# A graph layer on one core: ten edge buffers, a two-step loop body, source indices loaded step by step, nodes on 128 partitions

## The chip, the core and the metric

The kernel runs on one core of a Trainium2 chip. The metric is the device time of one execution in microseconds (us). A core has five engines with an instruction queue each: TensorE (PE, whose weight loads are listed as PEld), VectorE (DVE), ScalarE (ACT), GpSimd (POOL) and SyncE (SP), which here only issues DMAs. They meet through semaphores, and wait for them in the order of their own queue. DMA engines move data between memory and the on-chip buffers.

## The reference

There are 12,500 nodes of 64 features and E = 212,500 edges of 64 features. `src` and `dst` are the two nodes of an edge, and the edges are sorted by `dst`.

```python
h = jnp.maximum(_layernorm(x), 0.0)
msg_in = jnp.concatenate([h[src], edge_attr_64], axis=1)          # E x 128
msg = jax.nn.relu(msg_in @ W_pre + b_pre)                         # E x 128
z_sum = segment_sum(msg, dst);  deg = segment_sum(1, dst)
z = z_sum / jnp.maximum(deg, 1.0)[:, None]
g = jax.nn.relu(z @ W_up + b_up) + h
out = x + jnp.where(deg[:, None] > 0, g, h)
```

The expensive part is `h[src]`: one row of 256 bytes, picked by index, for each edge.

## The kernel before

**Chunks and steps.** The edges are taken in 415 chunks of 512 (128 partitions, J = 4 edges each) and a tail of 20 edges. U = 5 chunks are a step, and there are STEPS = 83. For a chunk n:

- SP loads its edge features into the right half of a buffer `comb[u]` (`load_edges`, L280-283).
- POOL gathers the source rows into the left half by four indirect DMAs of 128 rows each (`gather`, L383-389).
- PE turns the chunk (`turn`, L572-577), ACT copies the turned chunk out of PSUM (`chunk`, L483-493), PE multiplies it by W_pre (`multiply`, L579-584), and DVE takes the maximum with the negated bias (`message`, L812-816).
- DVE makes a one-hot matrix of `dst` relative to the chunk's first node (`one_hot`, L806-810); PE multiplies it with the messages (`sum_window`, L586-594), and DVE adds the result to the accumulator at the chunk's window (`add_window`, L818-831).

PE's order is turn(n), multiply(n-1), sum_window(n-2). DVE's is one_hot(n), message(n-1), add_window(n-2).

**Buffers.** There are five `comb` buffers. So both the edge load (L302-304) and the gather of chunk n (L402-404) wait until chunk n-5 is turned. POOL waits as well for ACT, which copies the four index columns of that chunk into `src_idx[u]` (L488).

**Outputs.** From step 3 on, each step finishes 150 nodes: ACT stages their sums (L496-498), PE projects them (L597-602), DVE makes the result (`finish`, L851-854), SP loads two parts for it and stores it (L314-320). SP's queue has these in one order with the edge loads: in step i it loads the edges of chunk 0, waits for the result of the step before and stores it, loads the edges of chunks 1 and 2, waits until that store has landed, loads the parts, and then the edges of chunks 3 and 4 (`loop_step`, L322-330).

**The start.** All indices of `src` and `dst` are loaded as 83 rows, one a step (L268 and L278). PE turns both into columns, ACT and DVE copy them out (L473 and L800). The first node of each chunk comes in one DMA of 415 single numbers (L271). The node table h is made in four pieces of 25 nodes on each of 125 partitions: DVE takes statistics (L731-735), ACT the root, and both normalize (L447-452 and L738-745); SP then stores the piece to `h_table` (L307-312). Gathers from `h_table` can only begin when all four are stored (L399). So the first RAW = 3 steps, 15 chunks, gather raw rows of x, and DVE normalizes them in place (`batch_statistics` and `batch_normalize`, L748-768). POOL gathers step 0 with indices of a small DMA (`first_src`, L262); for step 1 it waits for the turned columns (L394) and for turned chunks (L397).

**The middle and the end.** Between the two halves of the loop PE waits for DVE, which checks whether all edges lie in their windows (L900-917). After the loop come the tail and 2 x 250 nodes (EXTRA).

Of the kernel before, what the change touches and what calls it, by code (L numbers as in the profile page):

```python
# [5 lines left out]

def gnn_kernel(nc, x, src, dst, edge, W_pre, b_pre, W_up, b_up, out):  # L30
    f32, bf16, i32 = mybir.dt.float32, mybir.dt.bfloat16, mybir.dt.int32
# [17 lines left out]
    assert STEPS * U == CHUNKS and STEPS <= P and 0 < TAIL <= P and F == P  # L49


    NP = 125
    NK = N // NP
    PIECES = 4
    KA = [22, 22, 22, 14]
    KP = NK // PIECES
    assert NP * NK == N and PIECES * KP == NK

# [9 lines left out]

    FP = 75
    FIN = 2 * FP  # L70
    LAG = 3

    RAW = LAG
    BATCHES = [(n, min(n + 2, RAW * U)) for n in range(0, RAW * U, 2)]
    LOOP_FIN = STEPS - LAG

    HEAD = 1280
    ZERO_PAST = HEAD + 4096  # L80
    MIDDLE = STEPS // 2
    ZERO0 = 7
    ZEROINGS = [(row, first + k * (ACCW - first) // parts, first + (k + 1) * (ACCW - first) // parts)
                for row, first, parts in ((0, HEAD, 5), (1, ZERO_PAST, 3)) for k in range(parts)]
    assert ZERO0 + len(ZEROINGS) <= LAG * U
    EXTRA = (N - LOOP_FIN * FIN) // (2 * NP)
    G_FIN = N // (2 * NP)
    assert LOOP_FIN * FIN + EXTRA * 2 * NP == N and G_FIN * 2 * NP == N
    C = D + 1

    src_steps = src[0:TAIL0].rearrange("(i e) -> i e", i=STEPS)
    dst_steps = dst[0:TAIL0].rearrange("(i e) -> i e", i=STEPS)
    edge_chunks = edge[0:TAIL0, :].rearrange("(c p j) f -> c p j f", p=P, j=J)
    x_nodes = x.rearrange("(p k) f -> p k f", k=NK)

    h_table = nc.dram_tensor("h_table", [N, D], f32)
    h_table_nodes = h_table.rearrange("(p k) f -> p k f", k=NK)

    with ExitStack() as ctx:
# [6 lines left out]

# [3 lines left out]
        eps, eps_root = sb("eps", [P, 1]), sb("eps_root", [P, 1])  # L110
# [8 lines left out]

        x_area = sb("x_area", [P, NK * D])  # L120
        x_sb = x_area[0:NP, :].rearrange("p (k f) -> p k f", k=NK)
        stats = sb("stats", [NP, NK, 6])
        m_sum = sb("m_sum", [NP, NK])
        m_dif = sb("m_dif", [NP, NK])
        var = sb("var", [NP, NK])
        rstd = sb("rstd", [NP, NK])
        shift = sb("shift", [NP, NK])

        EROWS = RAW * U * J
        e_stats = sb("e_stats", [P, EROWS, 6])  # L130
        e_sum, e_dif, e_var, e_rstd = (sb(f"e_{name}", [P, EROWS]) for name in ("sum", "dif", "var", "rstd"))
        zeros = sb("zeros", [P, 1])
        h_nodes = sb("h_nodes", [NP, NK, D])
        base_f = sb("base_f", [STEPS, U])


        acc = sb("acc", [P, 2, ACCW])

        IDX = U * CHUNK
# [57 lines left out]
        ps_cnt, ps_bias = bank[7], bank[7]  # L199
        ps_g = bank[6]  # L200
        ps_f = bank[7]
        more_ps = [bank[7], bank[1]]
        src_banks, dst_banks = bank[0:4], bank[4:8]


# [792 lines left out]
```

## Time and profile before

| | |
|---|---|
| median of 3 runs | 2278.15 us (2277.98 to 2280.39) |
| profiled execution, span | 2684.0 us |
| profiled execution, its own time | not listed |
| granted TensorE clock, mean | 0.705 |
| busy: PE, PEld, POOL, DVE, ACT | 56%, 53%, 63%, 36%, 14% |
| HBM traffic | 127 MB, 47 GB/s |

The profiled execution takes 406 us more than the median of the others. "Busy" counts an instruction from its start to its end as the profiler has it; POOL is busy with a gather while it writes the descriptors, and the data comes later. A group of instructions has its line, its engine, what it writes and reads, how many there were, their total and mean time, and the idle time of the engine before them with what ended it.

### The profile page before, as it was taken

Reading aid. Unit: us, or ns where it says so; the run is one execution under the profiler, and the core shown is the slowest. Engines: PE = TensorE matmul, PEld = TensorE weight load, DVE = VectorE, ACT = ScalarE, POOL = GpSimd, SP = SyncE. Lnnn points to the kernel's source line nnn. Section 1 sums busy time; section 2 is a strip of 40 time slices with the busy share of each in tenths; the row PEclk is TensorE's granted clock in tenths of the full one; section 3 lists DMA queues with packets and bytes.
Section 4 is the critical chain, followed back from the end, with each engine's and each line's share of the span. In section 5 each row is a group of like instructions: output and inputs, shape, how many; then the busy total and the mean of one; then the engine's idle time right before and its main releaser. Section 6 shows DMA issues by size and latency. Waiting matters only on the chain.

```text
span 2684.0 us, 36139 instructions
## 1 busy us (share of the span) xinstructions
PE 1492.6 (56%) x9009; PEld 1412.8 (53%) x9009; DVE 966.0 (36%) x2800; ACT 366.5 (14%) x1011; POOL 1689.9 (63%) x1669
## 2 busy tenths in 40 slices
PE   0455565655555655555646555555555655655656
PEld 0455554555554655555645555555555545645545
DVE  2543333333333333333333333333333333333334
ACT  3331111111111111111111111111111111111111
POOL 3466666666666666666656666666666666666663
PEclk9776676676677677767666677776776676677667
DMA  1322121212122211112212121122221111221111
GB/s 57 103 53 45 44 53 44 46 44 45 44 49 47 48 44 44 44 44 47 49 40 49 44 44 44 44 47 46 48 46 44 44 44 45 50 50 44 44 45 40
DMA packets 316544, 127.02 MB, mean 47 GB/s; under 512 B 288537, under 2 KB 288803, under 8 KB 316363
## 3 DMA queue, kind: packets, MB, share of 16 engines
q1 hardware_dynamic: 263376, 72.35, 11.5%
q0 software_dynamic: 53152, 54.51, 9.2%
q8 instruction: 5, 0.08, 0.0%
q14 instruction: 11, 0.08, 0.0%
HBM read 120.31 MB, written 6.40 MB: 47 GB/s over the span
## 4 chain that ended last, share of the span: by engine, by line
another core or an unknown queue 30%; PE 29%; issue 19%; DVE 9%; DVEq 4%; DMA 4%; SPq 4%; ACT 1%; ACTq 0%
PE bank L582 12%; PE bank L592 10%; PE bank L576 6%; DVEq L820 3%; DVE deg_win L826 3%; DMA comb<-in_edge_attr_dram 2%; DMA acc<-in_dst_dram 2%; DVE acc L829 1%; SPq L273 1%; SPq L281 1%; DVE msg L815 1%; ACT comb_t L492 1%; DVE x_area L844 1%; PE bank L600 1%
## 5 line engine op out<-in xcount | busy, mean ns | idle before, releaser
L386 POOL DMA_INDIRECT comb<-h_table,src_idx x1600 | 1626.5, 1017 | 878.2 <-issue 481.7
L592 PE MATMUL bank<-onehot,msg 128*128 128x64 f32 x3320 | 621.5, 352 | 696.0 <-DVE acc L829 440.7
L592 PEld LDWEIGHTS bank<-onehot,msg 128*128 128x128 f32 x3320 | 597.3, 270 | 732.2 <-issue 644.9
L582 PE MATMUL bank<-w_pre,comb_t 128*128 128x128 f32 x3320 | 624.0, 348 | 168.4 <-ACT comb_t L492 100.4
L815 DVE TENSOR_TENSOR msg<-bank,b_neg 128x512 f32<-128x512 f32 x415 | 286.2, 690 | 1132.8 <-remote 601.9
L582 PEld LDWEIGHTS bank<-w_pre,comb_t 128*128 128x128 f32 x3320 | 572.6, 259 | 196.9 <-ACT comb_t L492 118.4
L576 PE MATMUL bank<-ident,comb 128*128 128x128 f32 x1660 | 348.2, 348 | 256.1 <-DMA comb<-in_edge_attr_dram 225.6
L576 PEld LDWEIGHTS bank<-ident,comb 128*128 128x128 f32 x1660 | 265.2, 197 | 270.1 <-DMA comb<-in_edge_attr_dram 201.9
L488 ACT ACTIVATE src_idx<-src_cols 128x4 int32 x400 | 81.8, 205 | 2184.7 <-remote 1347.3
L826 DVE TENSOR_REDUCE deg_win<-onehot 128x64 f32<-128x256 f32 x415 | 245.4, 591 | 51.3 <-issue 23.0
L829 DVE TENSOR_TENSOR acc<-acc,bank 128x64 f32 x415 | 90.6, 218 | 424.5 <-remote 375.8
L492 ACT ACTIVATE comb_t<-bank 128x512 f32<-128x512 f32 x415 | 240.2, 579 | 11.3 <-remote 10.3
L808 DVE TENSOR_TENSOR onehot<-iota,rel_cols 128x256 f32<-128x256 f32 x415 | 174.8, 421 | 14.1 <-issue 8.5
L831 DVE TENSOR_TENSOR acc<-acc,deg_win 128x64 f32 x415 | 94.6, 228 | 2.7
L386 POOL DMA_INDIRECT comb<-in_x_dram,src_cols x40 | 41.0, 1024 | 77.4 <-PE bank L576 63.6
L600 PE MATMUL bank<-w_up,x_area 128*75 128x65 f32 (+1 forms) x328 | 56.3, 265 | 1.5 <-ACT x_area L498 1.5
L601 PE MATMUL bank<-b_last,x_area 128*75 128x65 f32 (+1 forms) x328 | 55.8, 263 | 0.0
L600 PEld LDWEIGHTS bank<-w_up,x_area 128*75 128x75 f32 (+1 forms) x328 | 44.2, 182 | 1.6 <-issue 1.6
L601 PEld LDWEIGHTS bank<-b_last,x_area 128*75 128x75 f32 (+1 forms) x328 | 43.8, 180 | 0.0
L498 ACT ACTIVATE x_area<-acc 128x300 f32 (+1 forms) x82 | 36.9, 452 | 15.3 <-DVE acc L831 7.0
L565 PE MATMUL bank<-ident,acc 83*128 83x83 f32 x40 | 6.1, 348 | 47.1 <-ACT acc L465 47.1
L565 PEld LDWEIGHTS bank<-ident,acc 83*128 83x128 f32 x40 | 5.6, 227 | 47.3 <-issue 47.1
(92 smaller groups left out, 245.8 us busy)
## 6 DMA issues: line engine op xcount, KB each, us to landing
comb<-in_edge_attr_dram SPq DMA_DIRECT2D x415, 128.0 KB
comb<-h_table,src_idx POOLq DMA_INDIRECT x1600
x_area<-in_x_dram SPq DMA_DIRECT2D x4, 781.2 KB
h_table<-h_nodes SPq DMA_DIRECT2D x4, 781.2 KB
x_area<-in_x_dram SPq DMA_DIRECT2D x80, 37.5 KB
x_area<-h_table SPq DMA_DIRECT2D x80, 37.5 KB
out_dram<-x_area SPq DMA_DIRECT2D x80, 37.5 KB
acc<-in_src_dram SPq DMA_DIRECT2D x1, 830.0 KB
```

Of the source, the lines that this page charges most:

```text
L386: pool.indirect_dma_start(out=comb[u][:, j, 0:D], out_offset=None, in_=table[:, :], in_offset=bass.IndirectOffsetOnAxis(ap=index[:, j:j + ...
L492: act.activation(comb_t[SLOT[u]][:, :, :], ps_t[SLOT[u]][:, :].rearrange("p (j e) -> p j e", j=J), ACT.Copy).then_inc(evacuated, 1)
L576: last = pe.transpose(ps_t[SLOT[u]][:, j * P:(j + 1) * P], comb[u][:, j, :], ident[:, :])
L582: last = pe.matmul(ps_m[SLOT[u]][:, j * F:(j + 1) * F], comb_t[SLOT[u]][:, j, :], w_pre[:, :], start=True, stop=True)
L592: last = pe.matmul(ps_w[:, 0:WIN], msg[SLOT[u]][:, j, :], onehot[u][:, j, :], start=(j == 0), stop=(j == J - 1))
L600: pe.matmul(o, sums[:, 0, q, 0:p], w_up[:, :], start=True, stop=False)
L601: last = pe.matmul(o, sums[:, 1, q, 0:p], b_last[:, :], start=False, stop=True)
L808: dve.tensor_tensor(onehot[u][:, :, :], iota[:, 0:WIN].unsqueeze(1).broadcast_to([P, J, WIN]), rel.unsqueeze(2).broadcast_to([P, J, WIN]), ...
L815: dve.tensor_tensor(msg[SLOT[u]][:, :, :], ps_m[SLOT[u]][:, :].rearrange("p (j f) -> p j f", j=J), b_neg[:, :].unsqueeze(1).broadcast_to([ ...
L826: dve.tensor_reduce(deg_win[:, :], onehot[u][:, :, :].rearrange("p j w -> p w j"), AX.X, ALU.add).then_inc(deg_summed, 1)
L829: dve.tensor_tensor(z, z, ps_w[:, 0:WIN], ALU.add).then_inc(added, 1)
L831: dve.tensor_tensor(deg, deg, deg_win[:, :], ALU.add).then_inc(deg_added, 1)
```

## The change

- There are ten `comb` buffers, and the loop body holds two steps. A gather or an edge load of chunk n waits until chunk n-10 is turned.
- The `src` indices are no longer loaded whole, turned and copied. SP loads one step's indices in the gather's layout into one of two buffers `src_idx[k]`, as soon as the last gather that used the buffer has landed. ACT's copy in each chunk goes.
- The prologue has only RAW = 10 chunks that gather raw rows (with the first two index loads); chunks 10 to 14 gather from `h_table`, after it is stored.
- `dst` is loaded as 80 rows and 3 rows. The first nodes of the chunks are no longer loaded by a DMA of 415 numbers, but turned by PE from the loaded rows.
- The nodes lie on 128 partitions, 97 on each, and 84 nodes are left over in a 98th column. They are normalized in place, in pieces of 24, 24, 24 and 26 columns; ACT takes 17 of each, DVE the rest. DVE's clearing of the accumulator's head is ACT's.
- SP's order in the prologue: first indices, x piece 0, `dst`, x piece 1, second indices, x pieces 2 and 3, and then edges, weights and the small ones.
- The parts, results and their stores have two buffers and semaphores each, so SP does not wait for a store to land, and a store's wait is for a result of some steps before.
- PSUM: two banks each for turned chunks, products and window sums (before: three, three and one). `sum_window` waits for the add before the last one.
- The EXTRA parts are loaded in the prologue of SP's loop and added in the middle.

The core of the diff:

```diff
+    RING = 2 * U
+    RAW = 2 * U
+    PIECES = [(0, 24), (24, 48), (48, 72), (72, NK + 1)]
+    BY_ACT = 17
...
@@ SP
-            sp.dma_start(first_src[:, :, :], src[0:IDX].rearrange("(u p j) -> p u j", u=U, p=P)).then_inc(first_src_in, 16)
+            load_idx(0, 0)
             load_x(0)
-            sp.dma_start(src_f.bitcast(i32), src_steps).then_inc(src_in, 16)
-                sp.dma_start(base_row[:, 0:CHUNKS],
-                             dst[0:TAIL0].rearrange("(a c e) -> a c e", a=1, e=CHUNK)[:, :, 0]).then_inc(base_in, 16)
+            sp.dma_start(dst_f[0:DROWS, :].bitcast(i32), dst_steps[0:DROWS, :]).then_inc(dst_in, 16)
+            sp.dma_start(dst_f[DROWS:STEPS, :].bitcast(i32), dst_steps[DROWS:STEPS, :]).then_inc(dst_in, 16)
+            load_x(1)
+            load_idx(1, 1)
+            load_x(2)
+            load_x(3)
...
+            def load_idx(s, k):
+                sp.dma_start(src_idx[k][:, :, :], src_steps[bass.ds(s, 1), :, :, :].rearrange("i p u j -> (i p) u j")
+                             ).then_inc(idx_in[k], 16)
+            def load_next_idx(s, k, uses):
+                sp.wait_ge(h_in[4 + 5 * k], 16 * J * uses)
+                load_idx(s, k)
+            def load_next_edges(n, k):
+                sp.wait_ge(turned, n - (RING - 1))
+                load_edges(n, k)
...
+            with sp.Fori(2, BODIES) as i:
+                load_next_idx(2 * i + LAG, 1, i + 1)
+                for u in range(U):
+                    load_next_edges(RING * i + (FIRST + u), U + u)
+                store_result(2 * i - 3, 1)
+                load_next_part(2 * i - 1, 1)
+                load_next_idx(2 * i + (LAG + 1), 0, i + 2)
+                for u in range(U):
+                    load_next_edges(RING * i + (FIRST + U + u), u)
+                store_result(2 * i - 2, 0)
+                load_next_part(2 * i, 0)
@@ POOL
-            pool.wait_ge(src_cols_done, 4 + 1)
-            for i in range(1, RAW):
-                for u in range(U):
-                    pool.wait_ge(turned, i * U + (u - U + 1))
-                    gather(u, x, src_cols[:, i, u, :])
-            pool.wait_ge(h_stored, 16 * PIECES)
+            for n in range(RAW):
+                if n % U == 0:
+                    pool.wait_ge(idx_in[n // U], 16)
+                gather(n, x, src_idx[n // U][:, n % U, :])
+            pool.wait_ge(h_stored, 16 * (len(PIECES) + 1))
+            pool.wait_ge(idx_in[0], 32)
+            for n in range(RAW, FIRST):
+                pool.wait_ge(turned, n - (RING - 1))
+                gather(n % RING, h_table, src_idx[0][:, n % U, :])
+            with pool.Fori(0, BODIES) as i:
+                pool.wait_ge(idx_in[1], 16 * i + 32)
                 for u in range(U):
-                    pool.wait_ge(src_idx_set, i * U + (u - RAW * U + 1))
-                    pool.wait_ge(turned, i * U + (u - U + 1))
-                    gather(u, h_table, src_idx[u])
+                    pool.wait_ge(turned, RING * i + (FIRST + u - (RING - 1)))
+                    gather(U + u, h_table, src_idx[1][:, u, :])
...
@@ ACT
-            act.activation(src_f, src_f.bitcast(i32), ACT.Copy).then_inc(src_float, 1)
-                if not isinstance(i, int):
-                    act.activation(src_idx[u][:, :], src_cols[:, bass.ds(i + 1, 1), u, :].rearrange("p a j -> p (a j)"),
-                                   ACT.Copy).then_inc(src_idx_set, 1)
+            clear(0, 0, HEAD)
+            clear(1, 0, ZERO_PAST)
+            normalize(0)
+            normalize(1)
+            pair_root(0)
+            normalize(2)
+            pair_root(1)
+            normalize(3)
@@ PE
-            turn_indices(src_f, src_banks, src_turned)
+            for u in range(U):
+                last = pe.transpose(base_bank[0:1, u * STEPS:(u + 1) * STEPS], base_f[:, u:u + 1], ident[0:STEPS, 0:STEPS])
-                if not first:
-                    pe.wait_ge(added, n)
+                if not isinstance(n, int) or n >= 2:
+                    pe.wait_ge(added, n - 1)
@@ DVE, prologue in its new order
+            node_statistics(0)
+            normalize(0)
+            dve.wait_ge(dst_in, 32)
+...
+            node_statistics(1)
+            normalize(1)
+            pair_statistics(0)
+            pair_normalize(0)
+...
+            node_statistics(2)
+            normalize(2)
+...
+            pair_statistics(1)
+            pair_normalize(1)
+            node_statistics(3)
+            normalize(3)
```

## Rows read from the trace of the kernel before

**Rows 1.** The costliest groups of instructions, the whole span.

```profile
L386 POOL DMA_INDIRECT comb<-h_table,src_idx x1600 | 1626.5, 1017 | 878.2 <-issue 481.7
...
L488 ACT ACTIVATE src_idx<-src_cols 128x4 int32 x400 | 81.8, 205 | 2184.7 <-remote 1347.3
```

**Rows 2.** PE's weight loads in order of time: eight of one chunk, at two paces.

```profile
1011.81 0.97 PEld L592 LDWEIGHTS bank<-onehot,msg 128*128 128x128 f32 x8
...
1029.84 1.78 PEld L592 LDWEIGHTS bank<-onehot,msg 128*128 128x128 f32 x8 [5.86 <-issue]
```

**Rows 3.** The waits of POOL: waited for, us in total, times, longest.

```profile
POOL comb L386 <- issue: 501.1, 1514, 2.0
POOL comb L386 <- ACT src_idx L488: 379.2, 134, 11.2
```

**Rows 4.** POOL in order of time, the start: start us, us, what, idle before.

```profile
3.82 1.22 POOL L386 DMA_INDIRECT comb<-in_x_dram,first_src  x1 [2.03 <-issue]
...
87.47 1.01 POOL L386 DMA_INDIRECT comb<-in_x_dram,src_cols  x1 [57.40 <-PE bank L576]
...
150.88 1.01 POOL L386 DMA_INDIRECT comb<-h_table,src_idx  x1 [2.48 <-remote]
```

**Rows 5.** The end in order of time: two edge loads, their first use, the last chunk.

```profile
2655.62 1.36 SPq L281 DMA_DIRECT2D comb<-in_edge_attr_dram  x2
...
2658.09 1.11 PE L576 MATMUL bank<-ident,comb 128*128 128x128 f32 x4 [2.95 <-DMA comb<-in_edge_attr_dram]
...
2666.93 0.61 PE L576 MATMUL bank<-ident,comb 128*128 128x128 f32 x4
```

**Rows 6.** SP's DMAs in order of time, the start.

```profile
1.28 0.44 SPq L265 DMA_DIRECT2D x_area<-in_x_dram  x1
...
2.07 10.07 SPq L271 DMA_DIRECT2D base_row<-in_dst_dram  x1
...
44.43 40.26 SPq L281 DMA_DIRECT2D comb<-in_edge_attr_dram  x5
...
131.70 0.27 SPq L310 DMA_DIRECT2D h_table<-h_nodes  x1
```

**Rows 7.** ACT in order of time, the start.

```profile
2.15 3.60 ACT L437 ACTIVATE acc<-zeros 128x4096 f32<-128x4096 f32 x1
...
44.64 2.34 ACT L465 ACTIVATE acc<-acc 83x2560 f32<-83x2560 int32 x1 [29.43 <-DMA acc<-in_src_dram]
46.88 3.74 ACT L450 ACTIVATE h_nodes<-x_area,shift,rstd 125x64 f32<-125x64 f32 x11
```

**Rows 8.** DVE in order of time, the start.

```profile
10.69 3.26 DVE L712 BATCH_NORM_STATS2 stats<-x_area 125x6 f32<-125x64 f32 x25 [6.86 <-DMA x_area<-in_x_dram]
...
15.69 0.35 DVE L723 SCALAR_TENSOR_TENSOR h_nodes<-m_sum,x_area 125x192 f32<-125x192 f32 x1
...
56.01 1.10 DVE L712 BATCH_NORM_STATS2 e_stats<-comb 128x6 f32<-128x64 f32 x8
...
59.80 0.76 DVE L727 SCALAR_TENSOR_TENSOR comb<-comb,e_rstd 128x256 f32<-128x256 f32 x2
60.48 0.57 DVE L779 TENSOR_TENSOR base_ok<-base_row,base_min 1x415 int32<-1x415 int32 x1
...
85.13 2.07 DVE L793 TENSOR_SCALAR acc<-acc,base_f 83x512 f32<-83x512 int32 x5
...
89.57 2.09 DVE L800 COPY rel_cols<-bank 128x415 f32<-128x415 f32 x4
```

**Rows 9.** Groups with shapes kept apart, one of DVE's: busy us, mean ns.

```profile
L723 DVE SCALAR_TENSOR_TENSOR h_nodes<-m_sum,x_area 125x704 f32<-125x704 f32 x1 | 0.9, 885 | 0.0
```

**Rows 10.** POOL's gathers of the loop: duration in ns, least, median, most.

```profile
L386 POOL DMA_INDIRECT comb<-h_table,src_idx x1600: 1004/1010/1258, 150.9 to 2652.2; - x178
```

**Rows 11.** The wait of PE in the middle of the loop.

```profile
PEld bank L643 <- DVE outside L914: 16.5, 1, 16.5
```

More of the change, by code:

```diff
@@ L342, in _ @@
-            store_result(last, last * FIN, FP)
-            for e in range(EXTRA):
-                k = LOOP_FIN + e
-                sp.wait_ge(res_ready, k + 1)
-                sp.dma_start(nodes_of(out, after_loop(k), NP), more_res[e]).then_inc(stored, 16)
+            for g, (first, past) in enumerate(PIECES):
+                sp.wait_ge(h_by_act, g + 1)
+                sp.wait_ge(h_by_dve, g + 1)
+                past = min(past, NK)
+                sp.dma_start(h_main[:, first:past, :], nodes[:, first:past, :]).then_inc(h_stored, 16)
@@ L381, in _, with gather @@
                       ).then_inc(consts_made, 1)
-            def gather(u, table, index):
+            def gather(k, table, index):
                 pool.sem_inc(gathers_begun, 1)
@@ L524, in _ @@
-            act.wait_ge(acc_zero, 2 + len(ZEROINGS))
-            with act.Fori(LAG, STEPS) as i:
-                for u in range(U):
-                    chunk(i, u)
-                    if u == 2:
-                        act.wait_ge(added, i * U)
-                        act.wait_ge(deg_added, i * U)
-                        stage((i - LAG) * FIN, FP)
+                own = acc[:, :, bass.ds(first, 2 * p)].rearrange("q c (s p) -> q c s p", s=2)
+                act.activation(sums[:, :, :, 0:p], own, ACT.Copy).then_inc(staged, 1)
@@ new lines, in _, with turn @@
+            pe.wait_ge(dst_rel, U)
+            per_bank = U * J // 4
+            for q in range(4):
+                for m in range(per_bank):
+                    u, j = divmod(q * per_bank + m, J)
+                    last = pe.transpose(dst_banks[q][:, m * STEPS:(m + 1) * STEPS],
+                                        dst_f[:, u * CHUNK + j:(u + 1) * CHUNK:J], ident[0:STEPS, 0:STEPS])
+                last.then_inc(rel_turned, 1)
+            def turn(n, k, uses):
+                pe.wait_ge(edge_in[k], 16 * uses)
+                pe.wait_ge(h_in[k], 16 * J * uses)
@@ L638, in _ @@
-            pe.wait_ge(bias_made, 1)
-            with pe.Fori(LAG, MIDDLE) as i:
-                loop_step(i)
+            for n in range(FIRST):
+                if n < RAW and n % 2 == 0:
+                    pe.wait_ge(e_ready, n // 2 + 1)
+                turn(n, n % RING, n // RING + 1)
+                if n == 1:
+                    pe.wait_ge(rel_cols_done, 4)
+                    pe.wait_ge(weights_in, 16 * 4)
+                if n >= 1:
+                    multiply(n - 1, n - 1)
+                if n >= 2:
+                    sum_window(n - 2, n - 2)
+                if n == U + 1:
+                    pe.wait_ge(b_wide_made, 1)
+                    pe.matmul(ps_bias[:, 0:D], b_wide[:, :], w_up[:, 0:D], start=True, stop=True
+                              ).then_inc(bias_multiplied, 1)
@@ new lines, in _, with body @@
+            dve.wait_ge(acc_zero, 2 + len(ZEROINGS))
+            def body(i, first=False):
+                for u in range(RING):
+                    n, k = RING * i + (FIRST + u), FIRST + u
+                    one_hot(n, k)
+                    message(n - 1, k - 1)
+                    add_window(n - 2, k - 2)
+                    if u % U == 4:
+                        finish(2 * i + u // U, u // U, 1 if first else i + 1)
+            with dve.Fori(0, 1) as i:
+                body(i, True)
```

670 lines of the change are left out of this document (297 added, 373 removed).

## The prediction

> **What bounds the kernel now.** I read the costliest groups first, then the waits of the engine that they point to, then the stretches in order of time where it stands still. In the groups, GpSimd's gather leads: 1600 of 1017 ns [rows 1]. PE isn't the bound at either of the paces it shows: eight weight loads of a chunk take 0.97 or 1.78 us [rows 2], so the 20 of a whole chunk 2.4 or 4.5 us. The waits of POOL say where its idle time comes from [rows 3]. Most of the "issue" part is a fixed 0.30 us between two gathers, 1514 of them in 501 us. A gather thus costs 1.017 + 0.30 = 1.317 us and a chunk 5.27. Another 379 us are waits for ACT's copy of the indices, which itself follows the turned chunk; that is the ring of five at work.
>
> In order of time [rows 4] the start shows the first gather at 3.82, then 57.40 us idle before 87.47, and chunk 15 at 150.88. The 60 gathers before it cost 60 x 1.317 = 79.0 us, so 150.88 - 3.82 - 79.0 = 68 us are stalls. The rest of POOL's stalls lie in the loop: the last gather starts at 2652.2 [rows 10] where 1599 gathers behind 150.88 would put it at 2256.8, so 395 us.
>
> **Are the loop's stalls there without the profiler?** The profiled span is 2684 us, the median of the runs 2278.15. The profiled execution's own time isn't listed, so I make the sum twice, for before and for after, against that median. From chunk 15 on there are 1600 gathers: 150.88 + 1600 x 1.317 = 2258.1 us. Behind them come the last one's landing, for which I take 2 us (an estimate from 256 KB of edges landing in 2.5 us [rows 5]; the gather's landing isn't a row), and the end, from the last chunk's turn at 2666.93 [rows 5] to the span's end at 2684.0, 17.1 us. Together 2277.2, 1 us under the median. So I take it that the measured executions are bound by POOL throughout the loop with no stall worth naming there, and that the 395 us (and 12 more at the end, where the last turn comes 14 us behind the last gather) belong to the profiled execution. What the ring of ten removes in the loop is then worth nothing in the measured time, though it will show in the profiled one.
>
> **The change part by part.**
>
> *The start of POOL.* Ten chunks come first, with indices from two small loads. They end at 3.82 + 40 x 1.317 = 56.5 us, if the second index load is there at 30.2. It stands in SP's queue behind x piece 0, `dst` and x piece 1, 2.4 MB. Chunks 10 to 14 need `h_table`. So the question is when the table is stored: call it H.
>
> *H, by the loads.* Before, the first piece of x (0.78 MB on 125 partitions), issued at 1.28 [rows 6], is used at 10.69 [rows 8], 9.4 us later. `src`, 0.83 MB in 83 rows right behind it, reaches ACT at 44.64 [rows 7], 34 us later again, and the edge loads behind `dst` of the same shape hold SP for 40.26 us [rows 6]. The nearest row for loads on all 128 partitions are the edges: two of 128 KB, issued from 2655.62, are used at 2658.09 [rows 5], 256 KB in 2.5 us or 105 GB/s. I take 105 GB/s for x, for 80 rows of `dst` and for the stores; the bounds are this and the pace of before (83 GB/s for x, 34 us for `dst`). At 105, piece 0 lands at 8.8 us, the second indices at 24, and piece 3 at about 38.
>
> The Trainium skill, "DMA: Bandwidth & Descriptors", section "Why a DMA increments its semaphore by 16 and not by 1", says that a hardware-issued DMA uses as many engines as the largest number up to 16 that divides its slowest dimension: 1 for 83 rows, 5 for 125, 16 for 80 or 128. This trace agrees for the 34 us of 83 rows beside 9.4 us of 125. By that rule the new loads would run at three times x's pace of before, H would fall below 56.5, and the sum would be 2210.
>
> *H, by the engines.* DVE per piece [rows 8, 9]: 5.0 us for statistics and scales (10.69 to 15.69), and two passes over seven columns, 448 elements, between 0.35 us for 192 and 0.89 for 704, so 0.62 each: 6.2; four pieces 25. `dst` 2.07 and 0.3 for its base; two pairs of chunks of about 3.5 (1.10 and twice 0.76 of big passes, the rest small ones); first nodes 2.0, an estimate of one more pass like the 0.57 and what follows it; `rel_cols` 2.09 [rows 8]. Sum 38.4, less the last pass of 0.8. From 8.8 us on: last scales at 46.4. ACT's clears of 1280 and 5376 elements (3.60 us for 4096 [rows 7]) end at 8 us, beside the load. Its last 17 columns take 17 x 0.34 = 5.8 [rows 7]: 52.2. The store: 0.3 for issue [rows 6] and 0.82 MB at 105 GB/s, 7.8: H = 60.3. POOL waits 3.8 us there. PE must have turned chunk 0 by then; its pair is normalized by about 30 us, and chunk 4, needed 21 us after H, by about 60.
>
> *Taken out at nothing.* ACT's index copies (400 of 205 ns [rows 1]), the `src` transposes, ACT's conversion of 2.34 us [rows 7] and its copies out of PSUM: neither ACT nor PE is the bound in the loop, and in the prologue they stood ahead of pieces 0 and 1, not of the last one. If they ran on POOL they would count. The DMA of 415 numbers held SP's queue 10.07 us [rows 6] ahead of piece 1; its going is in H.
>
> *Put in.* One index load a step: 10 KB in 640 runs of 16 bytes, on SP ahead of five edge loads. It is issued when the step two before has been gathered, 26.3 us (20 x 1.317) before it is needed. The nearest row, the first indices of the same form, allows a gather at 3.82 [rows 4]. Behind this wait stand five edge loads, which have ten chunks' time. So nothing, with 80 times the lateness as the upper bound. The stores and parts now wait for a result of earlier steps: nothing, from both sides. In the middle of the loop PE waits 16.5 us for DVE [rows 11]; POOL's lead of 4 chunks (21 us) covers it before, of 9 chunks after. DVE's new wait there is for parts loaded long before.
>
> *The end.* Two adds of DVE and its wait for parts leave the chain. I take nothing; bounds 0 and -2 us, since the whole is 17.1.
>
> **Sum.** 3.82 + 1660 x 1.317 + 2 + 17.1 = 2209.1; the residual of the same sum for before, 1, makes 2210; the wait for H 3.8: **2214 us**, 64 below the median. Put the other way: 68 us of stalls go, 4 come.
>
> **Rivals.**
>
> *1. The loads keep their pace (0.11).* If `dst` still takes 34 us and an x piece 9.4, they land at 10.7, 45, 54, 64 and 73 us; then statistics and scales of piece 3, 5.3, ACT 5.8, the store 9.9: H = 94. POOL waits 38 us in all: 2248. For it: nothing in the trace shows a load of 80 rows. Against: 34 us and 9.4 for about the same bytes say that the shape decides.
>
> *2. The gathers are quicker unprofiled, and part of the loop's stalls real (0.07).* If the gap were 0.15 instead of 0.30 us, before's sum would be 150.88 + 1600 x 1.167 + 19.1 = 2037 and 241 us of stalls real; the change would take all of them: 3.82 + 1660 x 1.167 + 19.1 = 1960. Every value between is open. Against: the sum for before comes out within 1 us without it.
>
> *3. VectorE slows the gathers (0.03).* DVE's 38 us now lie beside gathers where POOL stood still before. In the loop, beside DVE's work, a gather took up to 1258 ns against a median of 1010 [rows 10]; 40 x 0.25 = 10 us: 2224. The Trainium skill, "SBUF — State Buffer", box "The 'DVE blocks DMA' trap (SWDGE)", says that GpSimd can't write descriptors while VectorE runs a two-port operation. By that all 38 us could be added, 2252; with 0.25 us as the most that any of 1600 gathers lost, this trace doesn't bear it out.
>
> *4. Slower than before: the step's indices come late (0.03).* The place is POOL's wait for `idx_in` at each step. SP's queue is in order, and an index load stands behind five edge loads, a result and the parts of the half before. If these held SP for more than 26.3 us, as five edge loads did with 40.26 us at the start [rows 6], POOL would stand still at each of 80 steps. It decides from 64 / 80 = 0.8 us of lateness a step; 2 us would make 2214 + 160 = 2374. Against: the edge loads of a step are 0.64 MB, 6 us at 105 GB/s.
>
> *5. No gain (0.01).* H comes at 125 us or later, as before, where the last piece was issued at 131.70 [rows 6].
>
> **Numbers.** The forecast has 0.75; its own range is 2200 to 2228. With rival 3, most of rival 1 and the nearest part of rival 2, the range is 2188 to 2242. 0.2% is 4.6 us, about what a measurement of this kernel can tell from no change. Faster: forecast and rivals 1 to 3, 0.96; slower: rival 4, 0.03; same: rival 5, 0.01.
>
> **What would show it.** In the profile of after: POOL's gathers with no gap but 0.30 from 3.8 to about 56 us; one wait of 0 to 8 us for the stored table; `dst` in use before 25 us; in the loop POOL's waits near zero, for turned chunks and for indices, so a profiled span near the measured time (2200 to 2300) instead of 400 us above it; the last chunk turned 2 to 5 us after the last gather. I am wrong if the mean from gather to gather in the loop isn't 1.317 us, if a wait for `idx_in` returns each step, or if the gain is far from the stalls that vanish ahead of chunk 15.

## The result, and the profile after

| | kernel before | changed kernel |
|---|---|---|
| median of the runs | 2279.22 us (4 runs, 2277.98 to 2280.39) | 2216.86 us (4 runs, 2214.31 to 2218.98) |
| ratio, 95% interval | 1 | 0.9727, 0.9715 to 0.9738 |
| profiled execution | span 2684.0 us | span 2212.3 us, its own time 2214.31 us |

The change takes 62.4 us away; 64 were predicted. The profiled execution of the changed kernel is one that was also timed, and its span is 2.0 us under its time. That speaks against taking the 400 us by which the profiled span of before stood above its runs as the profiler's price; experiment e0 below settles it.

The page of the changed kernel: the span, the engines, and the costliest groups.

```profile
span 2212.3 us, 34667 instructions
...
PE 1451.8 (66%) x8994; PEld 1400.1 (63%) x8994; DVE 970.0 (44%) x2750; ACT 324.1 (15%) x587; POOL 1684.5 (76%) x1669
...
L364 POOL DMA_INDIRECT comb<-h_table,src_idx x1620 | 1641.0, 1013 | 494.2 <-issue 493.9
L514 PE MATMUL bank<-ident,comb 128*128 128x128 f32 x1660 | 351.8, 350 | 705.1 <-DMA comb<-h_table,src_idx 695.4
```

The gather is what it was [rows 1]: 1013 ns of work, and 494.2 us idle before 1620 of them, 0.305 each. PE's idle time is waiting for gathers; it isn't the bound. POOL at "76%" is almost never free: nearly all of the other 24% are the gaps between two gathers, and the rest is the end, 20.8 us behind the start of the last gather. The waits of POOL in the changed kernel say the same (waited for, us, times, longest):

```profile
POOL comb L364 <- issue: 507.5, 1658, 2.1
POOL comb L364 <- DMA src_idx<-in_src_dram: 0.3, 1, 0.3
POOL comb L364 <- PE bank L514: 0.3, 1, 0.3
```

The 379.2 us for ACT's copy [rows 3] are gone, and the two waits that the change leaves or adds, for indices and for turned chunks, are one gap of 0.3 each. POOL in order of time, the start of the changed kernel (start us, us, what, idle before), and its gather of chunk 15:

```profile
3.86 1.21 POOL L364 DMA_INDIRECT comb<-in_x_dram,src_idx  x1 [2.07 <-issue]
...
56.27 1.01 POOL L364 DMA_INDIRECT comb<-in_x_dram,src_idx  x1 [0.30 <-DMA src_idx<-in_src_dram]
58.12 1.01 POOL L364 DMA_INDIRECT comb<-h_table,src_idx  x1 [0.84 <-issue]
...
84.44 1.01 POOL L364 DMA_INDIRECT comb<-h_table,src_idx  x1 [0.30 <-issue]
```

Before, 57.40 us were idle before one gather, and chunk 15 began at 150.88 [rows 4]. Now the largest gap after the first gather is 0.84 us, and chunk 15 begins at 84.44. That gap is at chunk 10, whose first gather waits for the stored table and for the third index load, which SP issues behind the table's stores.

**Where the time came from.** A second profile of the kernel before (e0, span 2271.8 us) has chunk 15 at 146.29 and the last gather of the loop at 2250.42:

```profile
146.29 1.02 POOL L386 DMA_INDIRECT comb<-h_table,src_idx  x1 [0.30 <-issue]
...
2250.42 1.01 POOL L386 DMA_INDIRECT comb<-h_table,src_idx  x1 [0.30 <-issue]
```

From there to here: 61.9 us less ahead of chunk 15; the loop from the first gather of chunk 15 to the last takes 2107.1 us here (84.44 to 2191.50) and 2104.1 there, 3.0 more; what follows is 20.8 here and 21.4 there, 0.6 less. In all 59.5 us, the difference of the two spans. The two profiles come from different batches. In another profile of the changed kernel (a0) the loop takes 2105.0 us (84.28 to 2189.24), so most of the 3.0 us is the difference between two executions. The whole gain lies in the first 150 us.

### The profile page after: what moved, and what is told of

It is laid out like the page before. It is cut to its first block, busy times and chain, and to the rows that moved or that the text cites. A ratio compares the mean times of both kernels' runs of the same rounds, so it can differ in the third digit from the quotient of the medians.

```text
span 2212.3 us, 34667 instructions
## 1 busy us (share of the span) xinstructions
PE 1451.8 (66%) x8994; PEld 1400.1 (63%) x8994; DVE 970.0 (44%) x2750; ACT 324.1 (15%) x587; POOL 1684.5 (76%) x1669
## 4 chain that ended last, share of the span: by engine, by line
POOL 71%; issue 22%; POOLq 3%; DVE 1%; ACT 1%; PE 1%; DMA 1%; DVEq 0%; SPq 0%; ACTq 0%
POOL comb L364 71%; POOLq L364 2%; ACT nodes L425 1%; DVE stats L637 1%; POOLq L362 0%; POOLq L381 0%; POOLq L385 0%; DMA nodes<-in_x_dram 0%; DMA src_idx<-in_src_dram 0%; POOLq L378 0%; PE bank L520 0%; PE bank L530 0%; DMA comb<-h_table,src_idx 0%; PE bank L537 0%; DVE nodes L647 0%
## 5 line engine op out<-in xcount | busy, mean ns | idle before, releaser
L364 POOL DMA_INDIRECT comb<-h_table,src_idx x1620 | 1641.0, 1013 | 494.2 <-issue 493.9
L514 PEld LDWEIGHTS bank<-ident,comb 128*128 128x128 f32 x1660 | 231.3, 176 | 753.4 <-issue 543.0
L520 PEld LDWEIGHTS bank<-w_pre,comb_t 128*128 128x128 f32 x3320 | 603.3, 271 | 28.5 <-issue 24.3
L530 PEld LDWEIGHTS bank<-onehot,msg 128*128 128x128 f32 x3320 | 561.8, 255 | 1.0 <-DVE msg L749 0.9
L530 PE MATMUL bank<-onehot,msg 128*128 128x64 f32 x3320 | 554.6, 326 | 0.5 <-DVE msg L749 0.5
L537 PE MATMUL bank<-w_up,sums 128*75 128x65 f32 x324 | 53.2, 257 | 2.7 <-ACT sums L453 2.7
L538 PE MATMUL bank<-b_last,sums 128*75 128x65 f32 x324 | 52.2, 253 | 0.0
L364 POOL DMA_INDIRECT comb<-in_x_dram,src_idx x40 | 41.5, 1038 | 14.0 <-issue 13.7
L537 PEld LDWEIGHTS bank<-w_up,sums 128*75 128x75 f32 x324 | 41.7, 174 | 2.8 <-issue 2.8
L538 PEld LDWEIGHTS bank<-b_last,sums 128*75 128x75 f32 x324 | 40.8, 171 | 0.0
L453 ACT ACTIVATE sums<-acc 128x300 f32 (+1 forms) x81 | 36.4, 450 | 4.7 <-DVE acc L860 4.6
```

What stands on the lines that cost most here:

```text
L364: pool.indirect_dma_start(out=comb[k][:, j, 0:D], out_offset=None, in_=table[:, :], in_offset=bass.IndirectOffsetOnAxis(ap=index[:, j:j + ...
L514: last = pe.transpose(ps_t[k % 2][:, j * P:(j + 1) * P], comb[k][:, j, :], ident[:, :])
L520: last = pe.matmul(ps_m[k % 2][:, j * F:(j + 1) * F], comb_t[k % 2][:, j, :], w_pre[:, :], start=True, stop=True)
L530: last = pe.matmul(ps_w[k % 2][:, 0:WIN], msg[k % 2][:, j, :], onehot[k % U][:, j, :], start=(j == 0), stop=(j == J - 1))
L537: pe.matmul(o, sums[:, 0, q, 0:p], w_up[:, :], start=True, stop=False)
L538: last = pe.matmul(o, sums[:, 1, q, 0:p], b_last[:, :], start=False, stop=True)
```

## The experiments

The theory: POOL's gathers are the bound at 1.317 us apiece, so only what makes POOL stand still counts, and in measured time that is only the start. The rivals: the ring of five did cost time in the loop; the shape of the loads isn't what held the start up; PE or the memory is the bound beside POOL. In each batch the kernel before was timed again on the same chip, and each ratio goes against its own batch (medians of before: 2272.90, 2273.59 and 2273.69 us).

**a0, the changed kernel again**, as the base for the others, without an edit.

> The changed kernel itself, beside the others on one chip: its ratio to the kernel before is 0.973 again, so about 2211 us on a chip where the one before takes 2273; the profile has no wait of POOL over 2 us behind the first gather.

Measured: 2212.29 us (2211.74 to 2212.68), ratio 0.9732 (0.9716 to 0.9748). Behind the first gather POOL has one gap over 0.31 us, 0.76 at chunk 10.

**e0, the kernel before again**, one run, without an edit, to see whether a profile of it always shows 2684 us.

> The kernel before once more, for its profile. If the profiled span of 2684 us belonged to that one execution, it is now near 2272; the first gather, the 57 us without one and chunk 15 at about 151 us come again. If the profiler slows this loop each time, the span is again some 400 us over the measured time.

Measured: 2273.59 us, span 2271.8. The waits of POOL in this second profile of the kernel before:

```profile
POOL comb L386 <- issue: 505.2, 1652, 2.0
POOL comb L386 <- PE bank L576: 64.6, 7, 56.6
...
POOL comb L386 <- ACT src_idx L488: 0.3, 1, 0.3
```

The 379 us of [rows 3] are 0.3 here: in an execution of the usual length the ring of five never stops the loop. The 64.6 us for turned chunks are the start. The prediction's decision to leave the loop's 395 us out was right; the reason is now seen in a profile and not only by a sum. What made that one execution slow stays open, but more than the ring of five was held up in it: PE stood still there in a place where it doesn't wait in e0. PE's window sums in that execution,

```profile
L592 PE MATMUL bank<-onehot,msg 128*128 128x64 f32 x3320 | 621.5, 352 | 696.0 <-DVE acc L829 440.7
```

and in e0:

```profile
L592 PE MATMUL bank<-onehot,msg 128*128 128x64 f32 x3320 | 549.5, 324 | 0.2 <-DVE acc L829 0.2
```

PE's 440.7 us of waiting for DVE's add are 0.2 us in e0. The index copy that POOL waited for follows the turned chunk, so POOL's 379 us may be only the last link of this; that isn't shown.

**e1, a ring of five in the loop alone.** The start keeps its ten buffers; from chunk 15 on, a gather or an edge load waits for the chunk five before.

```diff
-                    pool.wait_ge(turned, RING * i + (FIRST + u - (RING - 1)))
+                    pool.wait_ge(turned, RING * i + (FIRST + u - (U - 1)))
...
-                sp.wait_ge(turned, n - (RING - 1))
+                sp.wait_ge(turned, n - ((RING if isinstance(n, int) and n < FIRST else U) - 1))
```

> The changed kernel, but in the loop gathers and edge loads wait as a ring of five would (chunk n-5 turned instead of n-10). Theory (the loop is bound by POOL at 1.317 us a gather, the ring of ten is worth nothing there): 2217 us, within 5 us of the changed kernel, and POOL's waits in the profile stay under 20 us. Rival (part of the 395 us of loop stalls of before were real): slower than 2230, up to 2280, with POOL waiting for turned chunks in the loop.

Measured: 2212.05 us (2211.86 to 2213.05), ratio 0.9731 (0.9715 to 0.9748), which is a0's 0.9732. POOL's waits in e1:

```profile
POOL comb L364 <- issue: 506.7, 1656, 2.0
POOL comb L364 <- PE bank L514: 0.9, 3, 0.3
```

Three waits for turned chunks, each as short as a plain gap. The wider ring is worth nothing in the loop.

**e2, a ring of five throughout.** As e1, and in the prologue too:

```diff
             for n in range(RAW):
...
+                if n >= U:
+                    pool.wait_ge(turned, n - (U - 1))
                 gather(n, x, src_idx[n // U][:, n % U, :])
...
             for n in range(RAW, FIRST):
-                pool.wait_ge(turned, n - (RING - 1))
+                pool.wait_ge(turned, n - (U - 1))
```

> As the one before, and the gathers of chunks 5 to 14 in the prologue also wait for chunk n-5 to be turned. Theory (the gain comes from the start, and ten buffers are one part of it): PE turns chunk 2 only when ACT is through with the nodes, at about 53 us, where POOL would gather chunk 7 from 41: 10 to 14 us slower than the changed kernel, about 2229. Rival (buffers don't matter at the start, only the loads and the order do): 2217.

Measured: 2230.94 us (2230.14 to 2231.68), ratio 0.9816 (0.9799 to 0.9832), 18.9 us above e1. POOL in order of time, two places of e2:

```profile
57.36 1.00 POOL L364 DMA_INDIRECT comb<-in_x_dram,src_idx  x1 [16.58 <-PE bank L516]
...
82.47 1.00 POOL L364 DMA_INDIRECT comb<-h_table,src_idx  x1 [4.38 <-PE bank L516]
```

Chunk 7 stands 16.6 us, until PE has turned chunk 2. DVE has that chunk normalized at 41.7 us. What holds its turn is PE's order, in which the product of chunk 0 stands ahead of it, and that product waits for ACT's copy of the turned chunk, which stands behind ACT's last node columns. ACT and PE in order of time in e2:

```profile
52.87 1.05 ACT L450 ACTIVATE comb_t<-bank 128x512 f32<-128x512 f32 x2
53.58 2.05 PE L522 MATMUL bank<-w_pre,comb_t 128*128 128x128 f32 x8 [23.86 <-ACT comb_t L450]
```

Chunk 11 stands 4.4 us more, until chunk 6 is turned. So ten buffers at the start do count: they let POOL run ahead while DVE and ACT are at the nodes. I had put 10 to 14 us on it, with the right reason; the turn came 4 us later than I had it, and the second wait I had left out.

**e3, `dst` as one load of 83 rows.** One thing of the loads is undone in the changed kernel.

```diff
-            sp.dma_start(dst_f[0:DROWS, :].bitcast(i32), dst_steps[0:DROWS, :]).then_inc(dst_in, 16)
-            sp.dma_start(dst_f[DROWS:STEPS, :].bitcast(i32), dst_steps[DROWS:STEPS, :]).then_inc(dst_in, 16)
+            sp.dma_start(dst_f.bitcast(i32), dst_steps).then_inc(dst_in, 16)
...
-            dve.wait_ge(dst_in, 32)
+            dve.wait_ge(dst_in, 16)
```

> The changed kernel, but dst is loaded as 83 rows in one DMA. Theory (83 rows take some 34 us where 80 + 3 take a few, and H is made of what DVE does behind dst): dst comes at about 41 instead of 12 us, all of DVE's later work moves by 28, the table is stored at about 85, and the second indices, in the queue behind dst, come at over 40: POOL begins chunk 10 at 85 instead of 58, so 2244. Rival (another load or ACT paces the start): under 2225.

Measured: 2243.31 us (2242.92 to 2243.70), ratio 0.9870 (0.9853 to 0.9886), 31 us above the changed kernel. DVE in order of time in e3, the first use of `dst`:

```profile
43.98 0.17 DVE L694 CAST base_f<-acc 83x5 f32<-83x5 int32 x1 [32.43 <-DMA acc<-in_dst_dram]
```

and the same instruction in the changed kernel:

```profile
12.03 0.16 DVE L695 CAST base_f<-acc 83x5 f32<-83x5 int32 x1
```

Three rows fewer in the large load bring the same 0.83 MB 32 us sooner. That `dst` comes late has two followers on POOL, here the waits of e3:

```profile
POOL comb L363 <- DMA src_idx<-in_src_dram: 32.4, 2, 17.0
```

and SP in order of time in e3, the queue behind the 83 rows:

```profile
1.83 0.34 SPq L230 DMA_DIRECT2D acc<-in_dst_dram  x1
2.21 5.70 SPq L226 DMA_DIRECT2D nodes<-in_x_dram  x1
7.96 4.32 SPq L216 DMA_DIRECT2D src_idx<-in_src_dram  x1
12.32 25.24 SPq L226 DMA_DIRECT2D nodes<-in_x_dram  x2
```

SP, which issued the two pieces behind it in 1.1 us in the changed kernel, takes 25 us for them here. The second indices lie behind the 83 rows too, so POOL stands 17 us at chunk 5, and again 15.4 us at chunk 10. For the second wait the profile names not the table but the third index load, which SP issues behind the table's stores; POOL in order of time in e3:

```profile
88.49 1.01 POOL L363 DMA_INDIRECT comb<-h_table,src_idx  x1 [15.38 <-DMA src_idx<-in_src_dram]
```

How many of the 16 DMA engines a load uses can be read from the share of their time that SP's queue (q1) takes while little else is loading (packets, MB, share of 16 engines). The kernel before from 16 to 36 us, behind the 83 rows of `src`:

```profile
q1 hardware_dynamic: 47, 0.48, 5.8%
```

e3 from 20 to 36 us, behind the 83 rows of `dst`:

```profile
q1 hardware_dynamic: 38, 0.39, 6.0%
```

and the changed kernel from 2 to 6 us, with x and the 80 and 3 rows:

```profile
q1 hardware_dynamic: 770, 1.13, 101.1%
```

One engine of 16 is 6.25%.

**e4, the other way: the kernel before with `src` and `dst` as 80 and 3 rows each**, and nothing else of the change.

```diff
-            sp.dma_start(src_f.bitcast(i32), src_steps).then_inc(src_in, 16)
+            sp.dma_start(src_f[0:80, :].bitcast(i32), src_steps[0:80, :]).then_inc(src_in, 16)
+            sp.dma_start(src_f[80:STEPS, :].bitcast(i32), src_steps[80:STEPS, :]).then_inc(src_in, 16)
...
-            sp.dma_start(dst_f.bitcast(i32), dst_steps).then_inc(dst_in, 16)
+            sp.dma_start(dst_f[0:80, :].bitcast(i32), dst_steps[0:80, :]).then_inc(dst_in, 16)
+            sp.dma_start(dst_f[80:STEPS, :].bitcast(i32), dst_steps[80:STEPS, :]).then_inc(dst_in, 16)
...
```

> The kernel before, but src and dst are each loaded as 80 rows and 3 rows. Theory (the slow loads are most of the 68 us of stalls at the start): src at about 15, first chunk turned at about 35 instead of 87, chunk 15 gathered from about 100 instead of 151: 50 us faster than before, about 2228. Rival (the stalls come from five buffers and from turning the indices): over 2255. For the loop: the profiled span stays some 400 us above the measured time if that excess comes of the profiler and this loop, whatever the start.

Measured: 2222.38 us (2221.51 to 2223.66), ratio 0.9778 (0.9762 to 0.9794): 50.5 us below before, where 50 were expected. Most of what the whole change brings (61 us in this series) is had by splitting two loads. The change itself splits only `dst` and drops the load of `src` in 83 rows; what the two kernels have in common is that no load of 83 rows is left. The profiled span is 2220.3 us against a time of 2222.15, so here too nothing is left of the 400 us. POOL in order of time in e4, its longest wait and chunk 15:

```profile
37.26 1.26 POOL L388 DMA_INDIRECT comb<-in_x_dram,src_cols  x1 [7.20 <-PE bank L578]
...
94.86 1.01 POOL L388 DMA_INDIRECT comb<-h_table,src_idx  x1 [0.30 <-issue]
```

The 56.6 us stall is 7.2, and chunk 15 comes at 94.86 instead of 146.29: 51.4 us, which is the gain. 10.4 are left to the changed kernel's 84.44. The parts overlap and don't add up: the ten buffers are worth 19 us in the new order of the prologue (e2), yet all that is not the split is worth 10. SP in order of time in e4, the two loads of first nodes behind `src`:

```profile
2.48 0.90 SPq L272 DMA_DIRECT2D base_row<-in_dst_dram  x1
3.42 7.91 SPq L274 DMA_DIRECT2D base_row<-in_dst_dram  x1
```

The DMA of 415 numbers, which held SP 10.07 us before [rows 6], holds it 0.90 us here. So those 10 us were the price of the 83 rows ahead of it far more than its own.

**e5, three gathers a chunk.** The fourth gather of each chunk from chunk 10 on is left out (that quarter of the sources isn't fetched), to see what the bound is.

```diff
-                for j in range(J):
+                for j in range(J if table is x else J - 1):
```

> The changed kernel with three gathers a chunk instead of four from chunk 10 on, so the fourth edge of each group of four takes a row left from an earlier chunk. 405 gathers fewer. Theory (POOL's 1.317 us a gather is all there is): 533 us less than the changed kernel, about 1680. Rival (PE is close behind, 4.5 us a chunk at its slow pace against 3.95 of three gathers): about 1880, with PE's clock and waits deciding.

Measured: 1681.03 us (1680.72 to 1682.63), ratio 0.7397 (0.7385 to 0.7409). 405 gathers fewer take 531.3 us away, 1.312 us each: the whole price of a gather, gap included. The waits of POOL in e5:

```profile
POOL comb L364 <- issue: 383.1, 1250, 2.1
POOL comb L364 <- PE bank L514: 0.9, 3, 0.3
```

Even at three quarters of the gathers PE keeps up. So the rival that PE is close behind POOL falls. The mean granted clock rose to 0.901 in e5, from 0.770 in a0, and PE was busy 1170 us with the same 8994 matmuls that took it 1457 in a0, so PE's own work was quicker as well. How far PE is from the bound at 0.770 isn't shown by this run; e8 below shows it keeping up with a gather every 1.26 us at 0.764.

**e6, the next step's indices loaded last in each half**, behind the edges, the result and the parts.

```diff
             with sp.Fori(2, BODIES) as i:
-                load_next_idx(2 * i + LAG, 1, i + 1)
                 for u in range(U):
                     load_next_edges(RING * i + (FIRST + u), U + u)
                 store_result(2 * i - 3, 1)
                 load_next_part(2 * i - 1, 1)
+                load_next_idx(2 * i + LAG, 1, i + 1)
...
```

> The changed kernel, but in SP's loop each step's index load is issued behind the five edge loads, the store and the parts instead of ahead of them. Theory (26 us in hand, SP needs 5 to 10 for these): the same time within 3 us. Rival (the index load lands close to when POOL needs it): POOL waits for idx_in at 80 steps, slower by 80 us for each us of lateness.

Measured: 2208.46 us (2207.88 to 2210.16), ratio 0.9717 (0.9701 to 0.9733). No wait for indices appears, so rival 4's mechanism is far away even in the worst place of the queue. But it is 3.8 us faster than a0, and the runs of the two don't overlap, though the intervals of the ratios do. The groups of the two kernels, e6:

```profile
L364 POOL DMA_INDIRECT comb<-h_table,src_idx x1620 | 1636.7, 1010 | 493.8 <-issue 493.8
```

and a0:

```profile
L364 POOL DMA_INDIRECT comb<-h_table,src_idx x1620 | 1638.9, 1012 | 494.1 <-issue 493.8
```

2.2 of the 3.8 us lie in the gathers' own time. Why they are a little shorter wasn't found.

**e8, no bounds check in the gathers.** With POOL as the bound, whatever its gather does besides is worth a look. The edit leaves out the check that an index lies in the table; an index outside would no longer be caught. This case's indices all lie inside.

```diff
-                        in_offset=bass.IndirectOffsetOnAxis(ap=index[:, j:j + 1], axis=0),
-                        bounds_check=N - 1).then_inc(h_in[k], 16)
+                        in_offset=bass.IndirectOffsetOnAxis(ap=index[:, j:j + 1], axis=0)).then_inc(h_in[k], 16)
```

> The changed kernel without the bounds check of the loop's gathers (all indices lie within the table). It measures the price of a gather: if the check, or setting its register, is part of the 1.01 or the 0.30 us, the time falls by 1660 times that part (0.1 us would be 166 us). Theory (the two are the writing of 128 descriptors and a fixed gap, the check runs along): no change within 3 us.

Measured: 2117.55 us (2113.85 to 2119.68), ratio 0.9318 (0.9302 to 0.9333), 94.7 us below a0. The gathers of the changed kernel (ns least/median/most, first and last start):

```profile
L364 POOL DMA_INDIRECT comb<-h_table,src_idx x1620: 1006/1010/1246, 58.1 to 2191.5; - x180
```

and of e8:

```profile
L364 POOL DMA_INDIRECT comb<-h_table,src_idx x1620: 940/944/1231, 57.3 to 2092.7; - x180
```

Each gather is 66 ns shorter at the median and 60 ns in the mean (1012 in a0, 952 in e8), and 1660 times 60 ns is 100 us. The gap between two gathers stays 0.30 us. With the check a MOVE of 29 ns on POOL's sequencer goes from each gather; the time is saved in the gather's own duration. That the check runs along for nothing, as I had thought, is wrong. At chunk 10 POOL is now early enough for the profile to name what it waits for, the third index load:

```profile
57.33 1.16 POOL L364 DMA_INDIRECT comb<-h_table,src_idx  x1 [1.98 <-DMA src_idx<-in_src_dram]
```

**e9, the same in the kernel before.** Would a quicker POOL make the ring of five too narrow, or the change worth more?

> The kernel before without the bounds check of its gathers. Theory (its loop is bound by POOL alone, its start by loads): 1600 gathers are 0.06 us shorter, about 96 us, so some 2178, still 60 behind the changed kernel without the check. Rival (the ring of five is just wide enough at 1.317 us and not at 1.25): stalls come back, over 2190, and POOL waits for ACT's index copy in the loop.

Measured: 2177.00 us (2175.80 to 2180.73), ratio 0.9571 (0.9557 to 0.9586). The waits of POOL in e9:

```profile
POOL comb L386 <- issue: 504.1, 1653, 0.3
POOL comb L386 <- PE bank L575: 66.2, 5, 58.0
```

The waits are those of the start, as in e0. At 1.26 us from gather to gather the ring of five still suffices. The change is worth 59.5 us here (2177.00 to 2117.55, across two batches), and 61.3 with the check.

**e10, 64 rows a gather.** Half of the sources of each gather from `h_table` isn't fetched, to split a gather's price into a fixed part and one for each row.

```diff
+                rows = P if table is x else 64
...
-                        out=comb[k][:, j, 0:D], out_offset=None, in_=table[:, :],
-                        in_offset=bass.IndirectOffsetOnAxis(ap=index[:, j:j + 1], axis=0),
+                        out=comb[k][0:rows, j, 0:D], out_offset=None, in_=table[:, :],
+                        in_offset=bass.IndirectOffsetOnAxis(ap=index[0:rows, j:j + 1], axis=0),
```

> The changed kernel with 64 rows in place of 128 in each gather from chunk 10 on, so the other half of the left halves keeps old rows. It takes the 1.01 us of a gather apart. If it is all writing of descriptors: 0.51 us, and with the 0.30 us 1620 x 0.5 = 810 less, 1400 us or what PE then sets. If it is a fixed cost: 1.01 and no change.

Measured, one run: 2128.76 us. The gathers of e10:

```profile
L365 POOL DMA_INDIRECT comb<-h_table,src_idx x1620: 945/951/1593, 57.9 to 2107.7; - x180
```

Half of the rows saves 59 ns of 1010 at the median, and 83.5 us of a0's 2212.29 in all. The price is almost wholly one for each instruction: fewer gathers help (e5), and smaller ones help little. Whether one gather of more rows costs less than two wasn't run. With e8 this also answers the rival that the memory is a bound beside POOL: half of the gathered bytes take 4% off the time, and leaving out the bounds check, with all of the bytes, takes off 4% too.

**e11, the best of both**: no bounds check (e8) and the index load last (e6).

> The changed kernel without the bounds check and with each step's index load behind edges, store and parts: a candidate that is faster than both. If the two add up, 2118 less 4: 2114 us. If the 4 us of the moved index load were chance, 2118.

Measured: 2114.28 us (2113.34 to 2116.46), ratio 0.9302 (0.9289 to 0.9314). It beats the kernel before by 159 us and the changed one by 98. Its ratio can't be told from e8's 0.9318, so what the moved load adds isn't shown here.

## Why the prediction was right, and where its terms were off

**The sum.** By its terms chunk 15 begins at 60.3 + 20 x 1.317 = 86.6, the last gather 1599 x 1.317 = 2105.9 us later, and then come 1.3 + 2 + 17.1 = 20.4 and 1 for the residual: 2214. The profiled execution has 84.44, 2107.1, 20.8 and 2.0: 2214.3 us. The sizes are off by -2.2, +1.2, +0.4 and +1.0, and these cancel; that the number is so close is luck. The median, 2216.86, is 2.6 above that execution.

**What bounds it.** Right: e5 prices a gather at 1.312 us where 1.317 was taken, and the one wait per step that the change adds costs nothing. That 1.317 us holds so well is luck in part. The mean of 1.017 is that of the 2684 us execution, where e0 has 1.011, and the gap is 0.305 rather than 0.30; the two errors cancel. The row behind the gap, 501 us of "issue" 1514 times, gives 0.33 and not 0.30, so it held some longer gaps as well.

**The loop's stalls.** Right that they aren't in the measured time: e0 shows 0.3 us in place of 379, e1 shows that putting the narrow ring back costs nothing. Rival 2, with gathers quicker in unprofiled executions, has nothing left: here profiled and timed executions agree.

**The start of POOL.** The first gather at 3.86 (3.82 taken), the ten raw chunks' end at 57.3 (56.5). The last chunk is turned at 2194.12, 2.6 us behind the last gather, as forecast.

**H, by the loads.** Sized too slow, in the right order. The use of piece 0 in the changed kernel, DVE in order of time:

```profile
6.46 3.13 DVE L637 BATCH_NORM_STATS2 stats<-nodes 128x6 f32<-128x64 f32 x24 [5.32 <-DMA nodes<-in_x_dram]
```

It was issued at 1.29, so it is in use after 5.2 us, where 105 GB/s gave 7.5. The Trainium skill's rule on the largest divisor ("DMA: Bandwidth & Descriptors", section "Why a DMA increments its semaphore by 16 and not by 1") is borne out here: the 83 rows take 5.8% and 6.0% of the time of 16 DMA engines, one engine's worth (shown at e3), 83 rows against 80 and 3 are in use at 43.98 against 12.03 us (e3), and they make 50.5 us of the whole time (e4). By it POOL would not wait for the table at all, which is nearer to the 0.54 us seen (below) than my 3.8; its sum of 2210 is still further from the result, because of the other terms. Rival 1, the loads keeping their pace, was wrong on the same rows; e3 shows what its first half would have cost, 31 of the 34 us that it gave. (Its own figure, 2248, lies outside the 2188 to 2242 that I gave as holding most of it.) The 10.07 us that I put down to the DMA of 415 numbers belonged mostly to the 83 rows ahead of it (e4); as the sum took nothing from them, that misreading cost nothing.

**H, by the engines.** DVE's last scales came at 46.0, as predicted (46.4), though by three errors that cancel. The load came 2.3 us sooner. The first three pieces took 5.57 us each where I had 6.24, 2.0 us less in all, because DVE now makes the first pass over its columns while ACT takes the root. And DVE had two waits, 4.0 us, that I didn't have; DVE in the changed kernel:

```profile
25.65 0.20 DVE L684 RECIPROCAL e_rstd<-e_rstd 128x8 f32<-128x8 f32 x1 [2.96 <-ACT e_rstd L432]
39.70 0.20 DVE L684 RECIPROCAL e_rstd<-e_rstd 128x8 f32<-128x8 f32 x1 [1.01 <-ACT e_rstd L432]
```

They wait for a root on ACT, which stands behind ACT's 17 columns of the piece. The step that missed it is "two pairs of chunks of about 3.5": I summed DVE's own instructions and did not ask what is queued ahead of the root on ACT. ACT in the changed kernel, and its last columns:

```profile
19.69 5.74 ACT L425 ACTIVATE nodes<-nodes,shift,rstd 128x64 f32<-128x64 f32 x17 [0.78 <-DVE shift L667]
25.34 0.28 ACT L432 ACTIVATE e_rstd<-e_var,eps 128x8 f32<-128x8 f32 x1
...
46.23 5.74 ACT L425 ACTIVATE nodes<-nodes,shift,rstd 128x64 f32<-128x64 f32 x17 [0.91 <-DVE shift L667]
```

They end at 51.97 (52.2 predicted). The store was the other term too long: 8.1 us taken from ACT's end on, at most 6.2 seen up to POOL's next gather at 58.12. SP in the changed kernel:

```profile
52.38 0.42 SPq L260 DMA_DIRECT2D h_table<-nodes  x1
```

So POOL stood 0.54 us longer than its usual gap there instead of 3.8. H may not be what ended the wait at all. The third index load stands behind the stores in SP's queue, which the prediction didn't weigh, and where the wait is long enough to be named (e3, e8) it is named for that load. When the table itself had landed isn't shown.

**VectorE beside the gathers (rival 3).** The 40 gathers beside DVE's work of the start averaged 1038 ns against 1013 in the loop: 1 us in all, not 10. The rule of the Trainium skill ("SBUF — State Buffer", box "The 'DVE blocks DMA' trap (SWDGE)") speaks of VectorE's two-port operations alone. No run here shows that trap, and none tells whether any operation of the start is such a one, so the 38 us that I took it to allow were no test of it.

**Late indices (rival 4).** No wait at any step, not even with the load last in SP's queue (e6).

**The end.** 0.4 us longer than taken; two adds fewer in the chain can't be seen. The last results in the changed kernel leave at:

```profile
2208.25 1.91 SPq L327 DMA_DIRECT2D out_dram<-more_res  x2
```

**What the prediction didn't weigh** is how unevenly the parts count. That no load of 83 rows is left, of which the change names the half for `dst` in one line, is most of the gain when made alone (e4); ten buffers count at the start alone; the narrower ring in the loop costs nothing (e1). Nothing was run on the double result buffers alone, nor on 128 partitions alone; that they bring nothing measurable in the loop follows from POOL's waits, and what 128 partitions bring at the start is somewhere in the 10 us that e4 leaves.

## What to carry to other kernels

When one engine issues a fixed-price instruction all the time, count instructions times (duration + gap), add the stalls that precede the steady state, and check the sum against the timed runs before you believe a stall that only one profiled execution shows. Look at a load's row count before its bytes: here 83 rows against 80 and 3 decided 50 us. On the engine that is the bound, try every option of its instruction before you widen the buffers around it; here the bounds check is worth 95 us, at the price that a wrong index is no longer caught.

## What the runs showed of the hardware that was not expected

- The bounds check of an indirect gather costs 66 ns of 1010 at the median, on the engine that issues it.
- A gather of 64 rows takes 951 ns, one of 128 rows 1010 ns: nearly the whole is fixed.
- A load of 83 rows kept SP's queue at 5.8 to 6.0% of the 16 DMA engines' time, one engine's share; 80 and 3 rows and the x pieces beside them took 101.1%.
- A slow load holds up not only its reader but the issuing queue: with the 83 rows ahead, SP took 25.24 us for two loads that it issues in 1.12 us otherwise.
- One profiled execution of the kernel before took 2684.0 us of span where its second profile shows 2271.8, with stalls that appear in no other; PE waited 440.7 us for DVE's add there and 0.2 in the second. Its cause stays open.
- With a quarter of the gathers left out, the mean granted TensorE clock was 0.901 instead of 0.770; PE was busy 70% of the span instead of 66%.
- Moving one 10 KB load to the end of SP's step made the run 3.8 us shorter; that stays unexplained too.
